# A graph layer on one core: GpSimd's gathers wait for the aggregation group by group and read the table itself, and the message weight moves into W and b

**Profile.** One profiled execution on the slowest core, in us unless ns is written; L12 is line 12 of the kernel. 1 busy time (PEld: TensorE's weight loads), 2 busy tenths in 40 slices (PEclk: granted clock), 3 DMA queues, 4 the chain that ended last, 5 costly groups with the idle time before them and its releaser, 6 DMA issues.

```text
span 851.4 us, 22778 instructions
## 1 busy us (share of the span) xinstructions
PE 719.5 (85%) x7849; PEld 534.4 (63%) x7849; DVE 763.7 (90%) x2505; ACT 634.8 (75%) x1592; POOL 592.7 (70%) x601
## 2 busy tenths in 40 slices
PE   4889999999997887978887987878788887879884
PEld 4745555555546666766675766766677676667763
DVE  7989999999966889998998998989899899899985
ACT  2157777877723778887887988878788787878878
POOL 3037777776747777777777777777777777777750
PEclk9999999999998999999999999999999999999998
DMA  2001111111042677777777777777777687777773
GB/s 78 16 25 39 30 39 40 41 39 40 3 152 65 204 224 215 244 214 224 232 226 216 234 232 230 231 225 216 227 228 243 203 247 227 224 221 246 230 225 131
DMA packets 81022, 141.08 MB, mean 166 GB/s; under 512 B 19360, under 2 KB 20396, under 8 KB 80908
## 3 DMA queue, kind: packets, MB, share of 16 engines
q1 hardware_dynamic: 62476, 110.55, 39.2%
q0 software_dynamic: 18432, 29.08, 14.6%
HBM read 87.64 MB, written 51.92 MB: 164 GB/s over the span
## 4 chain that ended last, share of the span: by engine, by line
DVE 30%; PE 23%; POOL 20%; issue 12%; DMA 11%; ACT 3%; POOLq 0%; DVEq 0%; SPq 0%; ACTq 0%
POOL xg L514 19%; DMA xg<-in_x,now 11%; PE bank L646 9%; DVE stats L996 7%; DVE sel L980 5%; DVE rest L978 4%; DVE xl L983 4%; DVE h L989 3%; PE bank L595 3%; PE bank L540 2%; ACT y L1104 2%; PE bank L601 2%; PE bank L610 1%; PE bank L724 1%; DVE oh_s L873 1%
## 5 line engine op out<-in xcount | busy, mean ns | idle before, releaser
L514 POOL DMA_INDIRECT xg<-in_x,now x441 | 448.4, 1017 | 143.9 <-issue 133.3
L1104 ACT ACTIVATE y<-h,shift,rstd 128x128 f32<-128x128 f32 x784 | 321.6, 481 | 82.5 <-DVE shift L1007 81.5
L724 PE MATMUL bank<-wT,aggT 128*128 128x128 f32 x1568 | 233.1, 293 | 0.0
L724 PEld LDWEIGHTS bank<-wT,aggT 128*128 128x128 f32 x1568 | 195.1, 196 | 26.3 <-issue 7.8
L694 PE MATMUL bank<-sel,xg 128*128 128x308 bf16 (+11 forms) x685 | 165.6, 255 | 13.5 <-DVE xl L983 7.9
L477 POOL DMA_INDIRECT place_scratch<-word_col,place_row x135 | 135.6, 1005 | 54.6 <-issue 50.4
L696 PE MATMUL bank<-sel,rest 128*128 128x308 bf16 (+11 forms) x685 | 171.5, 253 | 0.0
L698 PE MATMUL bank<-sel,xl 128*128 128x308 bf16 (+11 forms) x685 | 161.4, 253 | 0.0
L989 DVE SCALAR_TENSOR_TENSOR h<-bank,aw,xt 128x512 f32<-128x512 f32 x196 | 145.0, 740 | 9.6 <-PE bank L724 9.3
L996 DVE BATCH_NORM_STATS2 stats<-h 128x6 f32<-128x256 f32 x392 | 147.4, 416 | 0.2
L978 DVE TENSOR_TENSOR rest<-xg 128x384 f32<-128x384 f32 x196 | 88.4, 451 | 48.0 <-DMA xg<-in_x,now 47.4
(11 more groups left out here) (152 smaller groups left out, 799.0 us busy)
## 6 DMA issues: line engine op xcount, KB each, us to landing
xt<-in_x SPq DMA_DIRECT2D x195, 256.0 KB
out<-y SPq DMA_DIRECT2D x195, 256.0 KB, 2.8
xg<-in_x,now POOLq DMA_INDIRECT x441, 3.6
hi_row<-hi_scratch SPq DMA_DIRECT2D x50, 128.0 KB
place_scratch<-word_col,place_row POOLq DMA_INDIRECT x135
place_scratch<-scattered SPq DMA_DIRECT2D x1, 441.0 KB, 3.6
scattered<-place_scratch SPq DMA_DIRECT2D x1, 441.0 KB, 3.2
src_rows<-in_src SPq DMA_DIRECT2D x1, 192.0 KB
```

Source lines behind the costliest of these rows:

```text
L514: nc.gpsimd.indirect_dma_start(out=xg[:, m, k], out_offset=None, in_=x, in_offset=bass.IndirectOffsetOnAxis(ap=now[:, m, k, 0:1], axis=0)) ...
L724: last = nc.tensor.matmul(OUT[u % RO][:, nodes[j]], aggT[:, u % RO, nodes[j]], wT[:], start=False, stop=True, skip_group_check=True)
L1104: nc.scalar.activation(y[:, u, j], h[:, u, j], ACT.Identity, bias=shift[:, u, j:j + 1], scale=rstd[:, u, j:j + 1]).then_inc(s_y, 1)
```

**Starting point.**

| what | value |
|---|---|
| time, median of 3 runs | 855.11 us (851.42 to 857.36) |
| the profiled execution | 853.6 us, span 851.4 us |
| DVE (VectorE) busy | 763.7 us, 90% of the span |
| PE (TensorE matmul) busy | 719.5 us, 85% |
| ACT (ScalarE) busy | 634.8 us, 75% |
| POOL (GpSimd) busy | 592.7 us, 70% |
| chain that ended last, by engine | DVE 30%, PE 23%, POOL 20%, issue 12%, DMA 11%, ACT 3% |
| DMA traffic | 141.08 MB, mean 166 GB/s |

**Computes.**

```python
row, col = src, dst
messages = jnp.einsum('ei,oi->eo', x[col], W) + b
out = jax.ops.segment_sum(messages * agg_weight, row, num_segments=x.shape[0])
h = x + out
m = jnp.mean(h, axis=-1, keepdims=True)
v = jnp.var(h, axis=-1, keepdims=True)
result = (h - m) / jnp.sqrt(v + 1e-05)
```

**Patch.** GpSimd's gathers take their indices from `table` and no longer from `now`; VectorE's copies into `now` are gone, and so is `now`. The first 16 groups wait for the first part of the table, those after for the whole of it, and each group from the 17th on for the count of aggregated groups, where before each period waited for its copy. VectorE's `sel` reads the node from `table` as well. The weight `aw` is multiplied into `wT` when ScalarE copies it out of PSUM, and into the bias (`baw`) before that is split into bf16 parts, so that the addition to `x` is a tensor_tensor and no longer a scalar_tensor_tensor. The slow branch is adapted likewise.

```diff
@@ GpSimd
                 def gather(g, u, n, period, m, mn):
-                    if u % SPAN_G == 0:
-                        pool.wait_ge(s_idx, period + 1)
+                    if g == 0:
+                        pool.wait_ge(s_idx, 1)
+                        pool.nop(nofuse=True)
+                    elif period >= RX:
+                        if g == RX * SPAN_G:
+                            pool.wait_ge(s_idx, 2)
+                        pool.wait_ge(s_agg, g - RX * SPAN_G + (2 if u % SPAN_G < SPAN_G - 1 else 1))
                         pool.nop(nofuse=True)
                     for k in CLASS[u % SPAN_G]:
                         nc.gpsimd.indirect_dma_start(
                             out=xg[:, m, k], out_offset=None, in_=x,
-                            in_offset=bass.IndirectOffsetOnAxis(ap=now[:, m, k, 0:1], axis=0)
+                            in_offset=bass.IndirectOffsetOnAxis(ap=table[:, period * LISTS + k, 0:1], axis=0)
                             ).then_inc(s_rest[m][u % SPAN_G] if k else s_first[m], 16)
@@ VectorE
-            after(V.tensor_copy(b_parts[:, 0], b_bc[:]))
-            after(V.tensor_tensor(b_res[:], b_bc[:], b_parts[:, 0], ALU.subtract))
+            after(V.tensor_scalar(baw[:], b_bc[:], aw[:], None, ALU.mult))
+            after(V.tensor_copy(b_parts[:, 0], baw[:]))
+            after(V.tensor_tensor(b_res[:], baw[:], b_parts[:, 0], ALU.subtract))
...
-                after(V.tensor_tensor(table[:, c, 1], tabq[:, c], emp[:, c], OR))
+                return V.tensor_tensor(table[:, c, 1], tabq[:, c], emp[:, c], OR)
             head = LISTS * RX
-            decode(0, head)
+            decode(0, head).then_inc(s_idx, 1)
...
-                for period in range(RX):
-                    V.tensor_copy(now[:, period].rearrange("p k w -> p (k w)"),
-                                  table[:, period * LISTS:period * LISTS + LISTS].rearrange("p k w -> p (k w)")).then_inc(s_idx, 1)
-                decode(head, NB)
-                def fetch(g, u, n, period, m, mn):
-                    if u % SPAN_G == 0 and not (g < RX * SPAN_G):
-                        at_least(dve, s_agg, g - (RX - 1) * SPAN_G)
-                        V.tensor_copy(now[:, m].rearrange("p k w -> p (k w)"),
-                                      table[:, bass.ds(period * LISTS, LISTS)].rearrange("p k w -> p (k w)")
-                                      ).then_inc(s_idx, 1)
+                decode(head, NB).then_inc(s_idx, 1)
                 def select(g, u, n, period, m, mn):
-                    dve.wait_ge(s_idx, period + 1)
+                    if g == 0 or g == RX * SPAN_G:
+                        dve.wait_ge(s_idx, 1 + period // RX)
...
                         V.tensor_scalar(sel[:, m % 2, k, 0:WIDTH[k]], iota_win[:, WIN[k]:WIN[k] + WIDTH[k]],
-                                        now[:, m, k, 1:2], None, ALU.is_equal).then_inc(s_sel, 1)
+                                        table[:, period * LISTS + k, 1:2], None, ALU.is_equal).then_inc(s_sel, 1)
...
-                    V.scalar_tensor_tensor(h[:, u].rearrange("p j d -> p (j d)"), OUT[u % RO][:], aw[:],
-                                           xt[:, u].rearrange("p j d -> p (j d)"), ALU.mult, ALU.add).then_inc(s_h, 1)
+                    V.tensor_tensor(h[:, u].rearrange("p j d -> p (j d)"), OUT[u % RO][:],
+                                    xt[:, u].rearrange("p j d -> p (j d)"), ALU.add).then_inc(s_h, 1)
...
-                    one(fetch, g + 13)
@@ ScalarE
-            nc.scalar.copy(wT[:], bank[7][:, 0:P]).then_inc(s_cvt, 1)
+            nc.scalar.activation(wT[:], bank[7][:, 0:P], ACT.Copy, scale=aw[:]).then_inc(s_cvt, 1)
```

More of the change, by code:

```diff
@@ L101, in gnn_resnorm_kernel @@
         aw = sb("aw", [P, 1])
+        baw = sb("baw", [P, D])
         b_res = sb("b_res", [P, D])
@@ L165, in gnn_resnorm_kernel @@
         table = sb("table", [P, NB, 2], i32)
-        now = sb("now", [P, RX, LISTS, 2], i32)
         xg = sb("xg", [P, RX, LISTS, D])
@@ L200, in gnn_resnorm_kernel @@
         shift = sb("shift", [P, R, 4])
-        baw = sb("baw", [P, D])
         xg1 = sb("xg1", [P, D])
@@ L293, in gnn_resnorm_kernel @@
         z_init = sem("z_init")
-        z_baw = sem("z_baw")
         z_xg = sem("z_xg")
@@ L900, in decode @@
                 after(V.tensor_scalar(tabq[:, c], i2[:, c], (GN - 1) << 16, 16, AND, LSR))
-                after(V.tensor_tensor(table[:, c, 1], tabq[:, c], emp[:, c], OR))
+                return V.tensor_tensor(table[:, c, 1], tabq[:, c], emp[:, c], OR)
             head = LISTS * RX
-            decode(0, head)
+            decode(0, head).then_inc(s_idx, 1)
             with dve.If(flag):
                 dve.wait_ge(z_init, 4)
-                V.tensor_scalar(baw[:], b_bc[:], aw[:], None, ALU.mult).then_inc(z_baw, 1)
-                dve.wait_ge(z_baw, 1)
                 with dve.Fori(0, C) as c:
@@ L917, in _ @@
                     dve.wait_ge(z_msg_ps, c + 1)
-                    V.scalar_tensor_tensor(msg[:], pM, aw[:], baw[:], ALU.mult, ALU.add).then_inc(z_msg, 1)
+                    V.tensor_tensor(msg[:], pM, baw[:], ALU.add).then_inc(z_msg, 1)
                     V.tensor_scalar(eq[:], pR, mine, None, ALU.is_equal).then_inc(z_eq, 1)
```

**Forecast.** The prediction took GpSimd issuing gathers to bound the kernel. An earlier first gather (0.4 us), a shorter drain (0.7) and slightly shorter gathers (1) summed to 2 us of 855; it forecast 853.0 us, range 843 to 858.

**Effect.** The edit saved 0.88% of the run time.

The changed kernel takes 848.15 us (median of 16 runs, 842.05 to 850.79) against 855.14 us (850.15 to 859.02): the ratio is 0.9912, with a 95% interval of 0.9888 to 0.9935, so 7.0 us less. Its profiled execution took 846.1 us, with a span of 844.3 us, against 853.6 and 851.4 us before.

What follows compares the result with a forecast made beforehand.

Steps and rivals of the forecast that it cites:

- GpSimd issuing gathers bounds the kernel: From about 242 us on, 441 gathers of 1017 ns plus 0.30 us gaps: 582 us of the 851 us span.
- gathers never stand waiting for indices or buffers: On GpSimd in the steady stretch, no gap before a gather is longer than 0.3 us.
- The feared price of some 145 more waits and nops: On GpSimd, a wait and nop per group might lengthen gaps by 0.07 us, giving 865 us; slower by over 1%: chance 0.11.
- The other feared term: On GpSimd, VectorE's altered phase might stretch gathers by 25 ns, giving 865 us; slower by over 1%: chance 0.11.
- VectorE's saved time lies off the path: On VectorE, shorter additions and removed index copies only turn into longer waits for gathers: some 28 us at most.
- 16 to 23 us were estimated for the additions: On VectorE, 196 additions would take 620 to 660 ns each against 740, saving 16 to 23 us of busy time.
- some 28 us at most: On VectorE, busy time saved by 45 fewer index copies of some 0.17 us each and the shorter additions together.
- The term that was mis-sized: On GpSimd, less VectorE work beside the gathers may shorten their 1017 ns; 2 ns each would be 1 us.
- The two small terms: First gather starts after the table's first 36 columns: 0.4 us saved; drain after the last gather, some seven additions: 0.7 us.

**Why the prediction was right in kind and short in size.**

The prediction was 853.0 us, the measured time 848.15 us: 2 us less were forecast and 7.0 came. The main cause of the measured outcome: gathers on GpSimd, which set the pace, were held less by VectorE's subtractions (the two instructions of each group, `rest` and `xl`, that split the gathered rows). Their mean fell from 1017 to 999 ns, 441 times 18 ns is 7.9 us, and the span fell by 7.1 us. That it is the subtractions that hold them was shown by putting in their place one-input instructions of the same length: gathers at 959 ns, a span of 825.2 us.

- That GpSimd issuing gathers bounds the kernel, at a mean of 1017 ns and a fixed gap of 0.30 us, was right. In all eight kernels profiled the gaps between the gathers sum to 134 us, and the span less the gathers' excess (their time above 952 ns each, the median) is 821.2 to 823.5 us, while the spans go from 825.2 to 853.2.
- That gathers never stand waiting for indices or buffers was right: no gap between two of them is over 0.32 us, before or after. The feared price of some 145 more waits and nops is nil: the gaps between gathers sum to 134.1 us before and 134.2 after. The other feared term, VectorE's altered phase stretching the gathers by 25 ns, named the right place, but with the wrong sign: they got 18 ns shorter. What the release by group is worth in itself was not settled: with the indices read from `table` and no fold, the kernel took 0.9953 of the time before with release by group and 0.9978 by period, and the intervals overlap.
- That VectorE's saved time lies off the path and would turn into waits for gathers was where the reasoning went short. Its sizes were too large: 16 to 23 us were estimated for the additions and 11.4 came (682 ns each against an estimate of 620 to 660), with 8.2 us of copies, against "some 28 us at most", where its own terms add up to 31. The estimate began from 451 ns for a subtraction of 384 columns, which is the mean over three widths: one of 384 columns takes 554 ns and one of 256 takes 415, and another 128 columns at that rate give 693 ns for 512, close to the 682. VectorE's wait for gathered rows did grow, from 48.0 to 53.1 us. But VectorE's work came back on the path through the gathers' length. With a neutral instruction of 151 ns in every second group, 14.8 us in all, added to the changed kernel, the gathers of the profiled execution were at 1017 ns again and the time was 0.9965 of the time before in place of 0.9912.
- The term that was mis-sized is the one that said less VectorE work beside the gathers might take 2 ns off each: it was 18 ns in the traces. The trace before held what was needed: gathers had a median of 952 ns and a mean of 1017, and of the 120 that took over 1000 ns, 101 began beside a subtraction. The mean was taken as a constant of the engine, with no question what its 65 ns above the median were. That the time fell inside the range owes something to the range's width, for the terms of its sum come to 2 us and 7.0 came.
- The two small terms: between the last instruction of the first 36 columns and the first gather 0.85 us pass in place of 1.29, the 0.4 us expected, but the sort before it ended 0.8 us later in that execution. What follows the start of the last gather was not shorter by 0.7 us: 28.2 us against 28.0.
- Which part did it: both. The fold alone took 0.9935 of the time before, the indices alone (gathers from `table`, no copies, release by group) 0.9953, together 0.9912. The fold touches nothing of GpSimd's work, so its share can only come by way of VectorE.

Why this change makes the holds shorter is open. Some 125 gathers begin beside a subtraction in either kernel; after the change less of the subtraction is left when they begin. Here is an estimate from the traces: if the 392 subtractions, with their measured lengths, fell at random against a gather every 1.32 us, the excess would be some 31 us before and 32 after. The kernel before (28.6 us), the two with only the indices changed (29.6 with release by group, 31.2 by period) and the one with the neutral instruction (28.6) lie near that; the changed kernel (20.8) and the one with the fold alone (23.2) lie clearly below. So it is the position of the subtractions against the gathers that became better than chance, and whether the amount of VectorE's work does that, or only the new order in time, was not separated: no run set the phase alone. One explanation, that a VectorE that keeps up with the gathers meets them at a worse place, doesn't carry the gain. Periods of nine gathers in which no subtraction waited for data had more excess (811 ns against 493 with one such wait before, 695 against 292 after), but there are 14 of them before and 11 after out of 49, which makes about 1 us of the 7.8. One execution's excess need not be that of the median: the kernel with the indices alone was profiled at 29.6 us, in the slowest of its twelve runs, so that its gain of 4 us in the median isn't seen in its trace.

**What to carry to other kernels.**

When GpSimd issues indirect DMAs back to back and sets the pace, compare their mean with their median. Here what was above was for the most part time held by VectorE (25.6 of 28.6 us beside the subtractions), and each microsecond of it was one of the kernel's. Look at what VectorE runs as the long ones begin: here subtractions with two SBUF inputs held the gathers, and so did fast copies, while reduces of one input did not. Such an instruction is the one to shorten, to replace by another form or to move. What VectorE does between them counts too, even though VectorE itself waits for data: an addition shortened by some 60 ns, in an instruction that holds nothing itself, gave 0.65% of the time.

**What the hardware showed that was not expected.**

- A gather that began beside a subtraction with two SBUF inputs and 0.13 us or more left to run ended some 0.825 us after its end, whether it had begun 0.1 or 0.4 us into it; alone it takes 0.952 us. From the difference of the two, an estimate: what is held comes some 0.13 us into the gather. A subtraction that began 0.15 us or more after a gather's start lengthened it little, by 9 and 5 ns on average.
- The subtractions with two SBUF inputs and tensor_reduce over the same columns took nearly the same time, 452 and 445 ns in the mean, but only the first held gathers. The scalar_tensor_tensor that added a PSUM and an SBUF operand (740 ns) and the tensor_tensor in its place (682 ns) did not hold them either: the gathers that began beside them and beside no subtraction, 119 before and 100 after, had less than 0.1 us of excess together.
- Copies of every second bf16 value, which stood in for the subtractions in one run, cost 0.6 ns for a further column, against 1.08 for the reduces that stood in for them in another. Gathers were held beside such copies too, as one of 1.34 us that began 0.03 us into a copy of 0.35 us and ended 1.02 us after it, with VectorE's next instructions, those that make the one-hot matrices, in between.
